# First boundary of a spectral graph kernel: six of eight banks turned by VectorE in 32x32 blocks, with the blocks moved by DMA

## Chip, cores and metric

One NeuronCore of a Trainium2 chip runs the whole program. The metric is the device time of one execution in microseconds (us), the median of three runs. TensorE is written PE in the profile, its weight loads PEld, VectorE is DVE, ScalarE is ACT, GpSimd is POOL and SyncE is SP.

## The reference

With `n = 4096` nodes and 128 features in float32, two layers share one 4096x4096 matrix `adj`:

```python
x_spec = einsum('nk,nc->kc', adj, x)                   # adj^T @ x
out0   = adj @ (exp(-evals * t)[:, None] * x_spec)
x      = layernorm(x + out0)
d      = rowsum(adj) ** -0.5
out1   = (d[:, None] * adj * d[None, :]) @ x @ W.T + b
return layernorm(x + out1)
```

## The kernel before

`adj` is read from HBM three times, once in each of three passes. A pass is 64 units. A unit is a 1 MB tile `raw` of 128 x 2048 float32 and 12 matmuls of 128x512, so there are 192 units. Every unit is split in two fp32r parts: ScalarE copies `raw` to `high` (`split_high`, lines 242 and 246), VectorE subtracts `high` from `raw` to get `low` (`split_low`, line 562). TensorE then computes three products per tile: stationary high by moving high, stationary low by moving high, and stationary high by moving `low`, which come last in the unit. `raw` has 10 buffers, `high` 6, `low` 5, so ScalarE may run up to six units ahead of TensorE and VectorE up to five. SP issues load `u` once `low` of unit `u - 10` has been written.

Pass 1 (units 0 to 63, lines 389, 394, 398) accumulates the transpose of `x_spec`, 128 features by 4096 nodes, in the eight PSUM banks of 128x512. The last two units are walked bank by bank (`last_row_bank`, lines 409, 410, 413), so that the banks end one after another.

Pass 2 (units 64 to 127, lines 429, 432, 438) wants nodes on partitions as its stationary operand. The first boundary therefore turns each bank: ScalarE copies it to SBUF (`evacuate`, line 272, buffers `evac`), TensorE transposes its four 128x128 tiles back into the same bank (`turn`, line 480), and VectorE reads the bank, times `coefs`, into `nodes` (`read_spectrum`, line 574). Group 0 of `nodes` is then split into `stat_high` (line 258) and `stat_low` (line 569), which unit 64 needs. Pass 2 goes through eight groups of `nodes`, eight units for each: group `g` is the stationary operand of units 64+8g to 71+8g, one unit for each bank. Its `stat_high` is made by ScalarE after `split_high` of unit 61+8g, its `stat_low` by VectorE after `split_low` of unit 62+8g. The first unit on a bank (64 to 71) must wait until what was in the bank has been read.

The order on each engine is written by hand. On TensorE, `turn(0)` to `turn(5)` follow banks 2 to 7 of `last_row_bank`, `turn(6)` follows unit 64 and `turn(7)` unit 65:

```python
            for k in range(2, BANKS):
                last_row_bank(k)
                turn(k - 2)
            bank_products(PASS)
            turn(6)
            bank_products(PASS + 1)
            turn(7)
```

On VectorE, the order after `split_low(64)` is `read_spectrum(0)`, `read_spectrum(1)`, `stat_low` of group 0, `read_spectrum(2)` to `(5)`, then units 65 and 66, `read_spectrum(6)`, unit 67, `read_spectrum(7)`, and units 68 on. All loads are issued by SP in the order of the units. The buffers `scaled` and `evac[2]` are idle during pass 2. Pass 3 and the second and third boundary have transposes or weight products of their own, which the change leaves as they are.

Of the kernel before, what the change touches and what calls it, by code (L numbers as in the profile page):

```python
# [5 lines left out]
def spectral_gcn_kernel(  # L6
# [4 lines left out]
    small: bass.AP,  # L11
    out: bass.AP,
):

# [18 lines left out]
    C = P  # L35
# [23 lines left out]
    HALF = GROUP // 2  # L59
    HALF_BANK = BANK // 2  # L60
    LAST_TILE = TILES - GROUP
    LAST_BANKS = [0, 4, 2, 3]

    order = [(g, k) for g in range(GROUPS - 2) for k in range(BANKS)]
# [17 lines left out]
    with ctx:  # L82
# [55 lines left out]
        evacuated = sem("evacuated")  # L138
        turned = sem("turned")
        bank_read = sem("bank_read")  # L140
        row_step = sem("row_step")
        row_pow_ready = sem("row_pow_ready")
        d_inv_ready = sem("d_inv_ready")
# [22 lines left out]

        block = ctx.enter_context(nc.Block())

        def tiles_of(g):
            return slice(g * GROUP, (g + 1) * GROUP)  # L170

# [6 lines left out]
        @block.sync  # L178
        def _(sp):
            def load_x(g):  # L180
                sp.dma_start(nodes[:, tiles_of(g), :], group_tiles(x[g * P:(g + 1) * P, :])).then_inc(x_loaded[g], 16)

            def load(u):
                if u >= RAWS:
                    sp.wait_ge(low_ready, through(u - RAWS))
                pas, s = divmod(u, PASS)
                if pas == 0:
                    source = adj[s * P:(s + 1) * P, 0:UNIT]
                else:
                    row = s if pas == 1 else order[s][0] * BANKS + order[s][1]  # L190
                    source = adj_t[row * P:(row + 1) * P, :]
                for p in range(0, pieces(u), 2 if u < SHARED else 1):
                    cols = piece_cols(u, p)
                    sp.dma_start(raw[u % RAWS][:, cols], source[:, cols]).then_inc(raw_loaded[u % RAWS][p], 16)  # L194

            def reload_x(h):
                sp.wait_ge(stat_ready, GROUPS + (h + 1) * GROUPS // HALVES)
                groups = slice(h * GROUPS // HALVES, (h + 1) * GROUPS // HALVES)
                sp.dma_start(nodes.rearrange("p (g m) c -> p g (m c)", g=GROUPS)[:, groups, :],
                             x.rearrange("(g p) n -> p g n", p=P)[:, groups, :]).then_inc(x_back[h], 16)  # L200

            load(0)
            load(1)
            sp.dma_start(nodes[:, 1:GROUP, :], x[0:P, C:GROUP * C].rearrange("p (m c) -> p m c", m=GROUP - 1))\
                .then_inc(x_loaded[0], 16)
            for u in range(2, UNITS):
                if u < PASS and u % BANKS == 4 and u // BANKS + 1 < GROUPS:
                    load_x(u // BANKS + 1)
                if u == SMALL:
                    sp.dma_start(small_sb[:, :], small).then_inc(small_loaded, 16)  # L210
                if u == PASS + LAST:
                    reload_x(0)
                if u == PASS + LAST + RAWS:
                    reload_x(1)
                load(u)
            for k in range(BANKS - 1):
                sp.wait_ge(result_ready, k + 1)
                cols = slice(k * GROUP * C, (k + 1) * GROUP * C)
                sp.dma_start(group_tiles(out[:, cols]), nodes[:, tiles_of(k), :]).then_inc(stored, 16)
            sp.wait_ge(last_normed, 1)  # L220
            first = LAST_TILE + HALF
            sp.dma_start(out[:, first * C:TILES * C].rearrange("p (m c) -> p m c", m=HALF),
                         nodes[:, first:TILES, :]).then_inc(stored, 16)
            sp.wait_ge(stored, 16 * (BANKS + 1))

        @block.scalar
        def _(act):
# [32 lines left out]
            def evacuate(c):  # L260
                pas, k = divmod(c, BANKS)
                if pas == 2:
                    act.wait_ge(products_done, ends[k] + 1)
                elif pas == 1:
                    act.wait_ge(products_done, PASS + LAST + k + 1)
                elif k % HALF_BANKS == HALF_BANKS - 1:
                    act.wait_ge(products_done, PASS - HALVES + k // HALF_BANKS + 1)
                else:
                    act.wait_ge(bank_done, k - k // HALF_BANKS + 1)
                if c >= EVACS:  # L270
                    act.wait_ge(turned, c - EVACS + 1)
                act.activation(evac[c % EVACS][:, :], psum[k][:, :], ACT.Copy).then_inc(evacuated, 1)  # L272

            def evacuate_first_half():
                act.wait_ge(half_done, 1)
                act.wait_ge(turned, 3 * BANKS - EVACS)
                for h in range(2):
                    cols = slice(h * HALF_BANK, (h + 1) * HALF_BANK)
                    act.activation(evac[(3 * BANKS - 1) % EVACS][:, cols], psum[BANKS - 1][:, cols], ACT.Copy)\
                        .then_inc(half_evacuated, 1)  # L280

            def scale(g):
# [35 lines left out]
                    stat_high_part(u // BANKS + 1)  # L318

            split_high(PASS)  # L320
            evacuate(0)
            evacuate(1)
            evacuate(2)
            stat_high_part(GROUPS)
            evacuate(3)
            evacuate(4)
            evacuate(5)
            split_high(PASS + 1)
            evacuate(6)
            evacuate(7)  # L330
            for u in range(PASS + 2, PASS + LAST + HIGHS):
                split_high(u)
                if u % BANKS == 5 and u // BANKS + 1 < 2 * GROUPS:
                    stat_high_part(u // BANKS + 1)
# [38 lines left out]
        def _(pe):  # L373
# [42 lines left out]
            def bank_products(u, between=None):  # L416
# [2 lines left out]
                G = pas * GROUPS + g  # L419
                if k == 0:  # L420
                    pe.wait_ge(stat_ready, G + 1)
                if g == 0:
                    pe.wait_ge(bank_read, (pas - 1) * BANKS + k + 1)
                s_high, s_low = stat_high[G % STATS], stat_low[G % STATS]
                a_high, a_low = high[u % HIGHS], low[u % LOWS]
# [38 lines left out]
            def weigh_tile(m):  # L464
                cols = slice(m * P, (m + 1) * P)
                return pe.matmul(psum[LAST_BANKS[m]][:, cols],
                                 evac[(3 * BANKS - 1) % EVACS][:, cols], w_t_sb[:, :], start=True, stop=True)

            def weigh_first_half():
                pe.wait_ge(layer_added, 5)  # L470
# [3 lines left out]

            def turn(c):
                k = c % BANKS
                pe.wait_ge(evacuated, c + 1)
                for m in range(GROUP):
                    cols = slice(m * P, (m + 1) * P)
                    mm = pe.transpose(psum[k][:, cols], evac[c % EVACS][:, cols], identity[:, :])  # L480
                mm.then_inc(turned, 1)

            def weigh(c):
                k = c % BANKS
                pe.wait_ge(evacuated, c + 1)
                for m in range(GROUP):
                    cols = slice(m * P, (m + 1) * P)
                    mm = pe.matmul(psum[k][:, cols], evac[c % EVACS][:, cols], w_t_sb[:, :], start=True, stop=True)  # L488
                mm.then_inc(turned, 1)

            pe.wait_ge(constants_ready, 4)
            for u in range(PASS - HALVES):
                row_products(u)
            last_row_bank(0)
            last_row_bank(1)
            for k in range(2, BANKS):
                last_row_bank(k)
                turn(k - 2)
            bank_products(PASS)
            turn(6)  # L500
            bank_products(PASS + 1)
            turn(7)
            for u in range(PASS + 2, PASS + LAST):
                bank_products(u)

            bank_products(PASS + LAST)
# [41 lines left out]
        def _(dve):  # L548
# [16 lines left out]
            def stat_low_part(G):  # L565
# [3 lines left out]
                dve.tensor_tensor(stat_low[G % STATS][:, :, :], source,  # L569
                                  stat_high[G % STATS][:, :, :].bitcast(fp32), ALU.subtract).then_inc(stat_ready, 1)  # L570

            def read_spectrum(k):
                dve.wait_ge(turned, k + 1)
                dve.tensor_tensor(nodes[:, tiles_of(k), :], group_tiles(psum[k][:, :]), per_tile(coefs, k), ALU.mult)\
                    .then_inc(bank_read, 1)

            def add_residual(k):
                if k % HALF_BANKS == 0:
                    dve.wait_ge(x_back[k // HALF_BANKS], 16)
                dve.wait_ge(turned, BANKS + k + 1)  # L580
                rows = nodes[:, tiles_of(k), :]
                dve.tensor_tensor(rows, group_tiles(psum[k][:, :]), rows, ALU.add).then_inc(bank_read, 1)

# [32 lines left out]
                last.then_inc(layer_added, 1)  # L616

            def layer(k):
                dve.wait_ge(turned, 2 * BANKS + k + 1)
                add_layer(k)  # L620
                dve.wait_ge(layer_added, k + 1)
                if k:
# [7 lines left out]
                    .then_inc(half_scales, 1)  # L630

            def close_tile(m):
                rest = evac[(3 * BANKS - 1) % EVACS][:, m * C:(m + 1) * C]
                dve.tensor_tensor(rest, psum[1][:, m * C:(m + 1) * C], rest, ALU.add).then_inc(half_evacuated, 1)

            def half_stats(h):
# [36 lines left out]

            dve.wait_ge(coefs_ready, 1)
            split_low(PASS)
            read_spectrum(0)
            read_spectrum(1)
            stat_low_part(GROUPS)
            for k in range(2, 6):
                read_spectrum(k)  # L680
            split_low(PASS + 1)
            split_low(PASS + 2)
            read_spectrum(6)
            split_low(PASS + 3)
            read_spectrum(7)
            split_low(PASS + 4)
            split_low(PASS + 5)
            for u in range(PASS + 6, PASS + LAST + LOWS):
                split_low(u)
                G = u // BANKS  # L690
                if u % BANKS == 6 and G + 1 < 2 * GROUPS:
                    stat_low_part(G + 1)
# [127 lines left out]
```

## Time and profile before

| what | value |
|---|---|
| median of three runs | 555.39 us (555.34 to 555.58) |
| the profiled execution's own time | 555.46 us |
| its span, first to last instruction | 553.7 us |
| TensorE busy | 541.9 us, 98% |
| VectorE busy | 498.5 us, 90% |
| ScalarE busy | 435.3 us, 79% |
| moved by DMA | 208.19 MB, mean 376 GB/s |
| mean granted TensorE clock | 0.997 |

The profiled execution lasts 1.8 us longer than its span (launch and end), and lies 0.07 us above the median. Busy time of TensorE is modelled, since matmuls overlap: a 128x512 matmul is shown with some 0.39 us, yet one starts every 0.23 us.

### The profile page before, as it was taken

Reading aid. Unit: us, or ns where it says so; the run is one execution under the profiler, and the core shown is the slowest. Engines: PE = TensorE matmul, PEld = TensorE weight load, DVE = VectorE, ACT = ScalarE, POOL = GpSimd, SP = SyncE. Lnnn points to the kernel's source line nnn. Section 1 sums busy time; section 2 is a strip of 40 time slices with the busy share of each in tenths; the row PEclk is TensorE's granted clock in tenths of the full one; section 3 lists DMA queues with packets and bytes.
Section 4 is the critical chain, followed back from the end, with each engine's and each line's share of the span. In section 5 each row is a group of like instructions: output and inputs, shape, how many; then the busy total and the mean of one; then the engine's idle time right before and its main releaser. Section 6 shows DMA issues by size and latency. Waiting matters only on the chain.

```text
span 553.7 us, 6560 instructions
## 1 busy us (share of the span) xinstructions
PE 541.9 (98%) x2444; PEld 448.0 (81%) x2444; DVE 498.5 (90%) x474; ACT 435.3 (79%) x422; POOL 50.7 (9%) x26
## 2 busy tenths in 40 slices
PE   6999999999999999999999999999999999999995
PEld 4877888888888888888888888788888888888885
DVE  4979889889897899998888888998999999999997
ACT  6878878878875997777777777879888879889675
POOL 0000000000000000500000000220121120220353
PEclk9999999999999999999999999999999999999998
DMA  8999999999999999999999999998999999997012
GB/s 334 415 418 421 420 420 419 419 418 422 418 422 421 421 422 421 420 421 421 422 419 423 414 421 414 413 351 324 368 401 420 391 367 407 368 378 296 0 68 85
DMA packets 32911, 208.19 MB, mean 376 GB/s; under 512 B 3568, under 2 KB 4208, under 8 KB 9328
## 3 DMA queue, kind: packets, MB, share of 16 engines
q1 hardware_dynamic: 32016, 206.01, 91.6%
q10 hardware_dynamic: 864, 1.77, 0.8%
q8 instruction: 19, 0.31, 0.2%
q14 instruction: 12, 0.10, 0.0%
HBM read 205.67 MB, written 2.10 MB: 375 GB/s over the span
## 4 chain that ended last, share of the span: by engine, by line
PE 90%; DMA 6%; DVE 2%; issue 1%; ACT 0%; SPq 0%; POOLq 0%; POOL 0%; ACTq 0%; DVEq 0%
PE bank L438 21%; PE bank L429 21%; PE bank L432 21%; PE bank L398 8%; PE bank L394 8%; PE bank L389 8%; DMA raw<-in_adj_dram 6%; PE bank L480 1%; DVE low L562 1%; PE bank L488 1%; PE bank L413 0%; PE bank L409 0%; PE bank L410 0%; ACT high L242 0%; SPq L194 0%
## 5 line engine op out<-in xcount | busy, mean ns | idle before, releaser
L562 DVE TENSOR_TENSOR low<-raw,high 128x2048 fp32r<-128x2048 f32 (+2 forms) x202 | 436.8, 2184 | 39.0 <-ACT high L242 17.5
L246 ACT ACTIVATE high<-raw 128x2048 fp32r<-128x2048 f32 x128 | 242.5, 1914 | 54.6 <-PE bank L438 54.1
L242 ACT ACTIVATE high<-raw 128x2048 fp32r<-128x2048 f32 (+2 forms) x74 | 124.8, 1687 | 32.7 <-DMA raw<-in_adj_dram 32.0
L438 PE MATMUL bank<-low,stat_high 128*128 128x512 f32 x508 | 137.4, 392 | 0.0
L429 PE MATMUL bank<-high,stat_low 128*128 128x512 f32 x508 | 136.2, 390 | 0.0
L432 PE MATMUL bank<-high,stat_high 128*128 128x512 f32 x508 | 135.9, 389 | 0.0
L432 PEld LDWEIGHTS bank<-high,stat_high 128*128 128x128 f32 x508 | 95.4, 188 | 20.0
L429 PEld LDWEIGHTS bank<-high,stat_low 128*128 128x128 f32 x508 | 95.1, 188 | 19.9
L438 PEld LDWEIGHTS bank<-low,stat_high 128*128 128x128 f32 x508 | 94.3, 188 | 18.8
L389 PE MATMUL bank<-high,stat_high 128*128 128x512 f32 x248 | 69.3, 395 | 5.5 <-ACT high L242 5.5
L398 PE MATMUL bank<-low,stat_high 128*128 128x512 f32 x248 | 69.3, 395 | 0.3 <-DVE low L562 0.2
L394 PE MATMUL bank<-high,stat_low 128*128 128x512 f32 x248 | 68.9, 393 | 0.0
L539 POOL TENSOR_TENSOR rstd<-var_eps,minus_half 128x4 f32<-128x4 f32 x15 | 40.9, 2725 | 272.4 <-DVE var_eps L592 272.4
L389 PEld LDWEIGHTS bank<-high,stat_high 128*128 128x128 f32 x248 | 47.2, 191 | 15.8 <-issue 5.8
L398 PEld LDWEIGHTS bank<-low,stat_high 128*128 128x128 f32 x248 | 46.8, 190 | 11.4 <-DVE low L562 1.8
L394 PEld LDWEIGHTS bank<-high,stat_low 128*128 128x128 f32 x248 | 47.1, 190 | 9.9
L536 POOL TENSOR_TENSOR row_pow<-row_safe,minus_half 128x32 f32<-128x32 f32 x1 | 7.4, 7422 | 224.5 <-DVE row_safe L707 224.5
L297 ACT ACTIVATE nodes<-nodes,shift,rstd 128x128 f32<-128x128 f32 x62 | 25.5, 482 | 3.0 <-DVE shift L596 2.1
L272 ACT ACTIVATE evac<-bank 128x512 f32<-128x512 f32 x23 | 13.6, 595 | 16.5 <-PE bank L438 11.1
L287 ACT ACTIVATE scaled<-nodes,d_shift,d_rstd 128x128 f32<-128x128 f32 x32 | 13.1, 483 | 3.0 <-DVE d_shift L601 3.0
L242 ACT ACTIVATION_READ_ACCUMULATOR high<-raw 128x1 f32 x74 | 13.6, 183 | 0.0
L587 DVE BATCH_NORM_STATS2 stats<-nodes 128x6 f32<-128x128 f32 x60 | 13.0, 280 | 0.1
(64 smaller groups left out, 136.9 us busy)
## 6 DMA issues: line engine op xcount, KB each, us to landing
raw<-in_adj_t_dram SPq DMA_DIRECT2D x128, 1024.0 KB, 10.1
raw<-in_adj_dram SPq DMA_DIRECT2D x56, 1024.0 KB, 21.2
raw<-in_adj_dram SPq DMA_DIRECT2D x12, 512.0 KB, 13.0
nodes<-in_x_dram SPq DMA_DIRECT2D x2, 1024.0 KB, 11.6
nodes<-in_x_dram SPq DMA_DIRECT2D x7, 256.0 KB, 21.4
out_dram<-nodes SPq DMA_DIRECT2D x7, 256.0 KB, 2.0
raw<-in_adj_dram ACTq DMA_DIRECT2D x2, 512.0 KB, 8.6
raw<-in_adj_dram SPq DMA_DIRECT2D x2, 256.0 KB, 3.4
```

What stands on the lines that cost most here:

```text
L242: act.activation(high[u % HIGHS][:, cols], raw[u % RAWS][:, cols], ACT.Copy, accum_out=row_parts[:, tile:tile + 1, h * HALF_BANKS + p])\
L246: act.activation(high[u % HIGHS][:, cols], raw[u % RAWS][:, cols], ACT.Copy)\
L272: act.activation(evac[c % EVACS][:, :], psum[k][:, :], ACT.Copy).then_inc(evacuated, 1)
L297: last = act.activation(rows, rows, ACT.Identity, bias=shift[:, c, m:m + 1], scale=rstd[:, c, m:m + 1])
L389: pe.matmul(psum[h * HALF_BANKS + q][:, :], s_high, a_high[:, cols], start=(tile == 0), stop=False)
L394: pe.matmul(psum[h * HALF_BANKS + q][:, :], s_low, a_high[:, cols], start=False, stop=False)
L398: mm = pe.matmul(psum[h * HALF_BANKS + q][:, :], s_high, a_low[:, cols], start=False, stop=False)
L429: pe.matmul(psum[k][:, :], s_low[:, m, :], a_high[:, cols], start=(g == 0 and m == 0), stop=False)
L432: pe.matmul(psum[k][:, :], s_high[:, m, :], a_high[:, cols], start=False, stop=False)
L438: mm = pe.matmul(psum[k][:, :], s_high[:, m, :], a_low[:, cols], start=False, stop=(g == GROUPS - 1 and m == GROUP - 1))
L539: pool.tensor_tensor(rstd[:, c, :], var_eps[:, c, :], minus_half[:, 0:GROUP], ALU.pow)\
L562: dve.tensor_tensor(low[u % LOWS][:, cols], raw[u % RAWS][:, cols], high[u % HIGHS][:, cols].bitcast(fp32), ALU.subtract).then_inc(low_rea ...
```

## The change

Banks 0 and 1 go as before. Banks 2 to 7 no longer use ScalarE's evacuation, nor TensorE's transpose. VectorE reads each of them from PSUM with one `transpose` instruction of 128x512, which turns every 32x32 block in place of its partition quadrant and writes the result to the bank's group of `nodes`. SP then moves the blocks to their partitions with 16 DMAs for a bank, each of 32 partitions by 128 values (16 KB, rows of 512 B), into `scaled` (even groups) or `evac[2]` (odd groups), in between the loads. `read_spectrum` of these banks waits for the DMAs, reads SBUF instead of PSUM, writes in runs of 32 values, and is made later: after `split_low` of unit 59+8g. The first unit on such a bank waits for the block turn alone. ScalarE's `split_high(65)` follows `stat_high` of group 0 directly.

```diff
+    TURNED = 2
+    BLOCK = 32
+    QUADS = P // BLOCK
+        def turn_number(c):
+            return c if c < TURNED else c - BANKS + TURNED
+        def evac_of(c):
+            return evac[turn_number(c) % EVACS]
+        def moved(g):
+            place = scaled.rearrange("p m c -> p (m c)") if g % 2 == 0 else evac[EVACS - 1]
+            return place.rearrange("p (q f) -> p q f", q=QUADS)
+        def moves_through(g):
+            return 16 * QUADS * QUADS * ((g - TURNED) // 2 + 1)
...
+            def move_blocks(g, a):
+                sp.wait_ge(blocks_turned, g - TURNED + 1)
+                if g >= TURNED + 2:
+                    sp.wait_ge(bank_read, g - 1)
+                turned_rows = nodes[:, tiles_of(g), :].rearrange("p m c -> p (m c)")
+                for q in range(QUADS):
+                    sp.dma_start(moved(g)[a * BLOCK:(a + 1) * BLOCK, q, :],
+                                 turned_rows[q * BLOCK:(q + 1) * BLOCK, a * P:(a + 1) * P])\
+                        .then_inc(blocks_moved[g % 2], 16)
...
+                if u in range(PASS + TURNED * BANKS - QUADS, PASS + LAST) and u % BANKS >= QUADS:
+                    move_blocks((u - PASS) // BANKS + 1, u % BANKS - QUADS)
...
             split_high(PASS)
-            evacuate(0)
-            evacuate(1)
-            evacuate(2)
+            for k in range(TURNED):
+                evacuate(k)
             stat_high_part(GROUPS)
-            evacuate(3)
-            evacuate(4)
-            evacuate(5)
-            split_high(PASS + 1)
-            evacuate(6)
-            evacuate(7)
-            for u in range(PASS + 2, PASS + LAST + HIGHS):
+            for u in range(PASS + 1, PASS + LAST + HIGHS):
                 split_high(u)
...
-                if g == 0:
+                if g == 0 and pas == 1 and k >= TURNED:
+                    pe.wait_ge(blocks_turned, k - TURNED + 1)
+                elif g == 0:
                     pe.wait_ge(bank_read, (pas - 1) * BANKS + k + 1)
...
-            last_row_bank(0)
-            last_row_bank(1)
-            for k in range(2, BANKS):
+            for k in range(BANKS):
                 last_row_bank(k)
-                turn(k - 2)
-            bank_products(PASS)
-            turn(6)
-            bank_products(PASS + 1)
-            turn(7)
-            for u in range(PASS + 2, PASS + LAST):
+                if k in range(2, 2 + TURNED):
+                    turn(k - 2)
+            for u in range(PASS, PASS + LAST):
                 bank_products(u)
...
+            def turn_blocks(k):
+                if k % HALF_BANKS == HALF_BANKS - 1:
+                    dve.wait_ge(products_done, PASS - HALVES + k // HALF_BANKS + 1)
+                else:
+                    dve.wait_ge(bank_done, k - k // HALF_BANKS + 1)
+                dve.transpose(nodes[:, tiles_of(k), :].rearrange("p m c -> p (m c)"),
+                              psum[k].rearrange("p (m a r) -> p a m r", m=GROUP, a=QUADS)).then_inc(blocks_turned, 1)
...
+                    dve.wait_ge(blocks_moved[k % 2], moves_through(k))
+                    dve.tensor_tensor(rows.rearrange("p m (q s) -> p q m s", q=QUADS),
+                                      moved(k).rearrange("p q (m s) -> p q m s", m=GROUP),
+                                      coefs[:, tiles_of(k)].unsqueeze(1).unsqueeze(3)
+                                      .broadcast_to([P, QUADS, GROUP, BLOCK]), ALU.mult).then_inc(bank_read, 1)
...
             split_low(PASS)
+            turn_blocks(2)
             read_spectrum(0)
+            turn_blocks(3)
+            stat_low_part(GROUPS)
             read_spectrum(1)
-            stat_low_part(GROUPS)
-            for k in range(2, 6):
-                read_spectrum(k)
+            turn_blocks(4)
+            turn_blocks(5)
             split_low(PASS + 1)
-            split_low(PASS + 2)
-            read_spectrum(6)
-            split_low(PASS + 3)
-            read_spectrum(7)
-            split_low(PASS + 4)
-            split_low(PASS + 5)
-            for u in range(PASS + 6, PASS + LAST + LOWS):
+            turn_blocks(6)
+            turn_blocks(7)
+            for u in range(PASS + 2, PASS + LAST + LOWS):
                 split_low(u)
+                if u % BANKS == 3 and TURNED <= u // BANKS + 1 - GROUPS < GROUPS:
+                    read_spectrum(u // BANKS + 1 - GROUPS)
```

## Rows read from the trace of the kernel before

**Rows 1.** The page: the chain that ended last, clock and DMA in 40 slices.

```profile
PEclk9999999999999999999999999999999999999998
DMA  8999999999999999999999999998999999997012
...
PE 90%; DMA 6%; DVE 2%; issue 1%; ACT 0%; SPq 0%; POOLq 0%; POOL 0%; ACTq 0%; DVEq 0%
```

**Rows 2.** The chain in order of time, 176 to 200 us: start, length, piece.

```profile
180.52 0.44 PE bank L480 x4
...
186.60 0.92 PE bank L429 x4
...
189.79 0.94 PE bank L429 x4
...
192.57 0.44 PE bank L480 x4
193.00 0.93 PE bank L429 x4
...
195.76 0.91 PE bank L429 x4
...
198.48 0.91 PE bank L429 x4
```

**Rows 3.** Timeline of PE at the boundary, and one weight load of unit 67: start, length.

```profile
180.13 0.39 PE L413 MATMUL bank<-low,stat_high 128*128 128x512 f32 x1
180.36 0.60 PE L480 MATMUL bank<-identity,evac 128*128 128x128 f32 x4
...
181.26 0.39 PE L413 MATMUL bank<-low,stat_high 128*128 128x512 f32 x1
...
197.19 0.87 PEld L438 LDWEIGHTS bank<-low,stat_high 128*128 128x128 f32 x4
```

**Rows 4.** Timeline of DVE, 165 to 260 us.

```profile
174.63 2.29 DVE L562 TENSOR_TENSOR low<-raw,high 128x2048 fp32r<-128x2048 f32 x1 [0.16 <-ACT high L246]
181.00 0.69 DVE L574 TENSOR_TENSOR nodes<-bank,coefs 128x512 f32<-128x512 f32 x1 [4.08 <-PE bank L480]
...
182.74 0.68 DVE L569 TENSOR_TENSOR stat_low<-nodes,stat_high 128x512 fp32r<-128x512 f32 x1
...
195.05 6.69 DVE L562 TENSOR_TENSOR low<-raw,high 128x2048 fp32r<-128x2048 f32 x3
```

**Rows 5.** Timeline of ACT at the boundary.

```profile
181.72 0.63 ACT L258 ACTIVATE stat_high<-nodes 128x512 fp32r<-128x512 f32 x1 [0.56 <-DVE nodes L574]
...
187.20 7.33 ACT L246 ACTIVATE high<-raw 128x2048 fp32r<-128x2048 f32 x4
```

**Rows 6.** SP's load issued at 197.4 us (unit 78), and its landing.

```profile
L194 SPq DMA_DIRECT2D raw<-in_adj_t_dram x1: 328/328/328, 197.4 to 197.4; - x1
...
DMA to landing us min/median/max: 10.0/10.0/10.0
```

**Rows 7.** Timeline of ACT in pass 1, where each load is awaited.

```profile
98.10 1.92 ACT L242 ACTIVATE high<-raw 128x2048 fp32r<-128x2048 f32 x1 [0.48 <-DMA raw<-in_adj_dram]
101.27 1.92 ACT L242 ACTIVATE high<-raw 128x2048 fp32r<-128x2048 f32 x1 [1.16 <-DMA raw<-in_adj_dram]
103.75 1.92 ACT L242 ACTIVATE high<-raw 128x2048 fp32r<-128x2048 f32 x1 [0.48 <-DMA raw<-in_adj_dram]
...
108.76 1.92 ACT L242 ACTIVATE high<-raw 128x2048 fp32r<-128x2048 f32 x1 [0.52 <-DMA raw<-in_adj_dram]
111.64 1.92 ACT L242 ACTIVATE high<-raw 128x2048 fp32r<-128x2048 f32 x1 [0.87 <-DMA raw<-in_adj_dram]
```

**Rows 8.** The page: DMA issues, KB each, median us to landing.

```profile
nodes<-in_x_dram SPq DMA_DIRECT2D x7, 256.0 KB, 21.4
...
small_sb<-in_small_dram SPq DMA_DIRECT2D x1, 144.5 KB, 21.2
```

More of the change, by code:

```diff
@@ L140, in spectral_gcn_kernel @@
         bank_read = sem("bank_read")
+        blocks_turned = sem("blocks_turned")
+        blocks_moved = [sem(f"blocks_moved{z}") for z in range(2)]
         row_step = sem("row_step")
@@ L265, in evacuate @@
                     act.wait_ge(products_done, PASS + LAST + k + 1)
-                elif k % HALF_BANKS == HALF_BANKS - 1:
-                    act.wait_ge(products_done, PASS - HALVES + k // HALF_BANKS + 1)
-                else:
[L269 to L272, printed above, removed]
+                else:
+                    act.wait_ge(bank_done, k + 1)
+                if c == BANKS:
+                    act.wait_ge(bank_read, BANKS)
+                if turn_number(c) >= EVACS:
+                    act.wait_ge(turned, turn_number(c) - EVACS + 1)
+                act.activation(evac_of(c)[:, :], psum[k][:, :], ACT.Copy).then_inc(evacuated, 1)
             def evacuate_first_half():
                 act.wait_ge(half_done, 1)
-                act.wait_ge(turned, 3 * BANKS - EVACS)
+                act.wait_ge(turned, turn_number(3 * BANKS - 1) - EVACS + 1)
                 for h in range(2):
                     cols = slice(h * HALF_BANK, (h + 1) * HALF_BANK)
-                    act.activation(evac[(3 * BANKS - 1) % EVACS][:, cols], psum[BANKS - 1][:, cols], ACT.Copy)\
+                    act.activation(evac_of(3 * BANKS - 1)[:, cols], psum[BANKS - 1][:, cols], ACT.Copy)\
                         .then_inc(half_evacuated, 1)
@@ L466, in weigh_tile @@
                 return pe.matmul(psum[LAST_BANKS[m]][:, cols],
-                                 evac[(3 * BANKS - 1) % EVACS][:, cols], w_t_sb[:, :], start=True, stop=True)
+                                 evac_of(3 * BANKS - 1)[:, cols], w_t_sb[:, :], start=True, stop=True)
             def weigh_first_half():
@@ L476, in turn @@
                 k = c % BANKS
-                pe.wait_ge(evacuated, c + 1)
+                pe.wait_ge(evacuated, turn_number(c) + 1)
                 for m in range(GROUP):
                     cols = slice(m * P, (m + 1) * P)
-                    mm = pe.transpose(psum[k][:, cols], evac[c % EVACS][:, cols], identity[:, :])
+                    mm = pe.transpose(psum[k][:, cols], evac_of(c)[:, cols], identity[:, :])
                 mm.then_inc(turned, 1)
@@ L484, in weigh @@
                 k = c % BANKS
-                pe.wait_ge(evacuated, c + 1)
+                pe.wait_ge(evacuated, turn_number(c) + 1)
                 for m in range(GROUP):
                     cols = slice(m * P, (m + 1) * P)
-                    mm = pe.matmul(psum[k][:, cols], evac[c % EVACS][:, cols], w_t_sb[:, :], start=True, stop=True)
+                    mm = pe.matmul(psum[k][:, cols], evac_of(c)[:, cols], w_t_sb[:, :], start=True, stop=True)
                 mm.then_inc(turned, 1)
@@ L570, in stat_low_part @@
                                   stat_high[G % STATS][:, :, :].bitcast(fp32), ALU.subtract).then_inc(stat_ready, 1)
-            def read_spectrum(k):
-                dve.wait_ge(turned, k + 1)
-                dve.tensor_tensor(nodes[:, tiles_of(k), :], group_tiles(psum[k][:, :]), per_tile(coefs, k), ALU.mult)\
-                    .then_inc(bank_read, 1)
+            def turn_blocks(k):
[5 more added lines that the diff above has]
+                              psum[k].rearrange("p (m a r) -> p a m r", m=GROUP, a=QUADS)).then_inc(blocks_turned, 1)
+            def read_spectrum(k):
+                rows = nodes[:, tiles_of(k), :]
+                if k < TURNED:
+                    dve.wait_ge(turned, k + 1)
+                    dve.tensor_tensor(rows, group_tiles(psum[k][:, :]), per_tile(coefs, k), ALU.mult)\
+                        .then_inc(bank_read, 1)
+                else:
+                    dve.wait_ge(blocks_moved[k % 2], moves_through(k))
[3 more added lines that the diff above has]
+                                      .broadcast_to([P, QUADS, GROUP, BLOCK]), ALU.mult).then_inc(bank_read, 1)
             def add_residual(k):
@@ L579, in add_residual @@
                     dve.wait_ge(x_back[k // HALF_BANKS], 16)
-                dve.wait_ge(turned, BANKS + k + 1)
+                dve.wait_ge(turned, turn_number(BANKS + k) + 1)
                 rows = nodes[:, tiles_of(k), :]
@@ L618, in layer @@
             def layer(k):
-                dve.wait_ge(turned, 2 * BANKS + k + 1)
+                dve.wait_ge(turned, turn_number(2 * BANKS + k) + 1)
                 add_layer(k)
@@ L632, in close_tile @@
             def close_tile(m):
-                rest = evac[(3 * BANKS - 1) % EVACS][:, m * C:(m + 1) * C]
+                rest = evac_of(3 * BANKS - 1)[:, m * C:(m + 1) * C]
                 dve.tensor_tensor(rest, psum[1][:, m * C:(m + 1) * C], rest, ALU.add).then_inc(half_evacuated, 1)
```

## Prediction

> **What bounds the kernel now.** I read the chain that ended last first: TensorE holds 90% of it, the DMA 6%, and all else 3% or less [rows 1]. The DMA part is the start. In order of time the chain is an unbroken run of TensorE pieces through the boundary [rows 2]. So TensorE sets the end, at the full clock in every slice around here [rows 1], and a microsecond taken from it there is a microsecond of the total, provided that ScalarE, VectorE and the loads keep up. The same chain gives its pitch: a unit takes 198.48 - 195.76 = 2.72 us, one bank's three closing matmuls a quarter of it, 0.68, and a `turn` 0.44 more, from 180.52 for the first of the eight to 192.57 for the last [rows 2]. Next come the timelines of VectorE and ScalarE, since work moves onto the first and off the second, and last the loads: the DMA engines are full in nearly every slice up to the second boundary [rows 1], so whatever the blocks' DMAs cost pushes later loads back.
>
> **What goes from TensorE.** Six of eight turns. Four stand ahead of unit 64: 4 x 0.44 = 1.76 us, so its piece begins at 186.60 - 1.76 = 184.84. The other two follow units 64 and 65. From 186.60 to 195.76 three units take 9.16 us with them [rows 2], and 3 x 2.72 = 8.16 without: 1.00 us. **Sum: 2.76 us**, if nothing new makes TensorE wait.
>
> **What VectorE does in place of it.** No block transpose is in the trace. The nearest row is a 128x512 pass from PSUM, 0.69 us [rows 4]. I take T = 0.69 for it. Below that I see nothing to expect, as no 128x512 pass in these rows is shorter than 0.68, and a shorter one would only widen a margin. Above, a 4-byte element might need two passes of the array, 2 x 0.69 less a start, some 1.2 us, or one per byte, for which the nearest row is the pass over four times the elements, 2.29 [rows 4]. I lean to 0.69, being the row of the same elements and the same memory; both others stay as bounds.
>
> VectorE has been idle since 174.63 + 2.29 = 176.92, and `low` of unit 64 is done [rows 4]. In the new order:
> - Bank 2 ends at 180.13 + 0.39 = 180.52 [rows 3]. Its block turn runs from 180.55 to 181.24. TensorE's `turn(0)` ends at 180.36 + 0.60 = 180.96 [rows 3], so `read_spectrum(0)`, which began at 181.00 before [rows 4], now ends at 181.87.
> - ScalarE's `stat_high` takes 0.63 [rows 5], to 182.53. Bank 3 ends at 181.26 + 0.39 = 181.65 [rows 3]; its block turn fills VectorE's wait, to 182.50. `stat_low` takes 0.68 [rows 4], to 183.24. Unit 64 wants it at about 184.6.
> - From here VectorE is never idle. Back to back a `split_low` costs 6.69/3 = 2.23 [rows 4], 0.06 less than alone, hence a 128x512 pass 0.63. Read 1: 183.87. Block turns 4 and 5: 185.13. `low` of 65: 187.36. Block turns 6 and 7: 188.62. `low` of 66: 190.85.
>
> TensorE wants `low` of unit u 1.43 us after that unit's piece begins (weight load at 197.19, unit at 195.76 [rows 2, 3]). Unit 65: 184.84 + 2.72 + 1.43 = 188.99 against 187.36. Unit 66: 191.71 against 190.85, **the narrowest place, 0.86 us**. After it VectorE gains 0.49 a unit. So T may be 0.69 + 0.86/6 = 0.83 before TensorE waits at all. Queued behind each late block turn are the `low` of 65 and 66, and TensorE alone waits for those. At T = 1.23 the same list (the turn of bank 3 now outlasts its cover) ends at 193.98, 2.27 late. At T = 2.29 it is 6 x 1.60 - 0.06 - 0.86 = 8.7 late.
>
> **What ScalarE does.** It loses six evacuations and starts unit 65 at 182.5, with 1.83 a unit in a row (7.33/4 [rows 5]): unit 66 is ready at 186.2, where VectorE asks at 188.6. No cost. Later `stat_high` of group 2, behind `split_high(77)`, waits for `read_spectrum(2)`. That read comes at about 211.6, ScalarE stands some 3 us behind its wait, and TensorE reaches unit 78 at 184.84 + 14 x 2.72 = 222.9, so its buffers cover it.
>
> **What moves.** Six `read_spectrum`, 0.63 each in a row, leave the boundary for one in each group. Unit 75's `low` ends at 190.85 + 9 x 2.23 + 0.63 = 211.6. A group of VectorE is then 8 x 2.23 + 2 x 0.63 = 19.1 against TensorE's 21.76. Its writes in runs of 32 I price at nothing extra; at twice the time there would still be 2 us over in a group. It is covered.
>
> **What the DMAs cost.** 16 DMAs of 16 KB for a bank, 96 in all, go through the queue of the loads. SP issues a load in 0.33 us [rows 6]; four small ones in front of each of four loads are some 1.3 us, under VectorE's 2.23, and their waits are met long before. Behind them stand loads. Landing is what counts. Load 78 is issued at 197.36 and lands 10.0 later, at 207.4 [rows 6]; the queue, not the issue, sets that, and eight more loads take 20 us (pitch about 2.5; 2.48 in pass 1 [rows 7]). Let e be what a bank's 16 DMAs take of the stream. The last blocks of group g land at 207.4 + 20(g - 2) + (g - 1)e. TensorE wants the next `low`, of unit 76, at 184.84 + 12 x 2.72 + 1.43 = 218.9, so the blocks at 218.9 - 2.29 - 0.69 = 215.9, and 21.76 later for each further group. Group 2 allows e = 8.5, group 7, the tightest, (324.7 - 307.4)/6 = 2.88. Below that VectorE and ScalarE may wait for blocks, TensorE doesn't.
>
> No row shows such a DMA. By bytes: 256 KB of `x` stretch a load's interval from 2.48 to 3.17 us, 0.69 [rows 7, 8]. By rows: `small`, 128 rows of 1156 B, stretches one to 2.88, 0.40 [rows 7, 8], thus 3.1 ns a row, and 512 rows make 1.6. By DMAs: if all of those 0.40 were the price of a DMA, 16 make 6.4. I take 1.6, as short rows are what these have most in common with `small`, and keep 0.69 and 6.4.
>
> At this place the Trainium skill (DMA: Bandwidth & Descriptors, section Bandwidth) speaks against the change: transfers under 64 KB are dominated by their descriptors, with 0.68 us for a 4 KB one in its table. If each block DMA held the queue for that long, an estimate from the page would be 10.9 us a bank, and the time some 600 us; no row here shows a DMA that small.
>
> **Forecast.** Everything hidden: 555.46 - 2.76 = 552.70 for the profiled execution, whose time lies 0.07 above the median, so **552.6 us**. Own range 552.2 to 553.5, the upper end for T near 1.0 (6 x 0.31 - 0.86, 1.0 us of waiting). Chance 0.70.
>
> **Rivals.**
> - *VectorE becomes the bound for two units* (T near 1.2). For it: the margin is 0.86 us over six instructions of unseen length. Against: all of VectorE's rows go by elements. TensorE waits 2.27, and the gain is 0.49: 554.9. Chance 0.12, of which 0.03 stays a gain over 0.2%.
> - *The same, one pass per byte* (T = 2.29): 8.7 - 2.8 = 5.9 slower, 561.3. Slower than before from T = 1.29, by over 0.2% from T = 1.49. Chance 0.05.
> - *The blocks' DMAs hold up the loads* (the other side, one mechanism). The place is `low` of unit 116, behind `read_spectrum(7)`. TensorE waits 6e - 17.3: the gain is undone at e = 3.35, and the kernel is 0.2% slower from e = 3.5, which is 0.22 us a DMA. At e = 6.4: 21.1 - 2.8 = 18.3 more, 573.7. For it: the engines are full already. Against: 8 units leave 1.76 us of DMA time over, and the ring of loads is well ahead by then. Chance 0.08. It is also how the skill's rule on small transfers would act.
> - *The gain is taken back elsewhere* (a wait at the second boundary, loads too late there): within 0.2%, about 555. Against: VectorE idles in every unit of late pass 2, by the same pitch of 2.72 against 2.29 [rows 2, 4], which takes up what was put off. Chance 0.05, 0.02 of it slower.
>
> **Numbers.** 0.2% is 1.1 us, about what a measurement of this kernel can tell from no change. Faster: 0.70 + 0.03 = 0.73. Within: 0.09 + 0.03 = 0.12. Slower: 0.05 + 0.08 + 0.02 = 0.15. The range goes from 552.2 to 555.1 and takes in the case T = 1.23; it leaves out the two slow cases and some of the last, 0.15.
>
> **What would show it.** L480 from 64 to 40 matmuls (24 fewer); the chain unbroken on TensorE through 184 to 195; unit 64 at 184.8 and unit 67 at 193.0; six transposes of about 0.7; VectorE without an idle gap from 182.6 to 211; ScalarE waiting once, some 3 us, for `nodes` before `stat_high` of group 2; the small DMAs landing in about 10 to 13 us. Wrong if TensorE waits for `low` at unit 65 or 66 (T over 0.83), or for `low` behind a `read_spectrum` (e over 2.9).

## The result, and the profile after

| | before | after |
|---|---|---|
| median | 555.42 us (six runs, 555.22 to 555.58) | 560.11 us (six runs, 557.73 to 561.57) |
| the profiled execution | 555.46 us, span 553.7 | 560.23 us, span 558.4 |

The kernel became slower: ratio to the kernel before 1.008, interval 1.0069 to 1.0091. Beside the 4.7 us the spread is new: 0.4 us before, 3.8 after.

At the first boundary TensorE and VectorE did what was forecast. The chain in order of time, to hold against [rows 2]:

```profile
180.52 0.44 PE bank L511 x4
181.65 0.44 PE bank L511 x4
184.86 0.91 PE bank L460 x4
...
193.02 0.91 PE bank L460 x4
```

Two turns are left, unit 64 begins at 184.86 (forecast 184.84) and unit 67 at 193.02, where it was 195.76: 2.74 us gained. The timeline of VectorE, to hold against [rows 4]:

```profile
180.56 0.72 DVE L603 STREAM_TRANSPOSE nodes<-bank 128x512 f32<-128x512 f32 x1 [3.68 <-PE bank L442]
...
182.55 0.69 DVE L595 TENSOR_TENSOR stat_low<-nodes,stat_high 128x512 fp32r<-128x512 f32 x1
...
187.16 1.30 DVE L603 STREAM_TRANSPOSE nodes<-bank 128x512 f32<-128x512 f32 x2
188.39 11.06 DVE L588 TENSOR_TENSOR low<-raw,high 128x2048 fp32r<-128x2048 f32 x5
...
210.98 0.68 DVE L614 TENSOR_TENSOR nodes<-scaled,coefs 128x512 f32<-128x512 f32 x1
...
324.35 0.69 DVE L614 TENSOR_TENSOR nodes<-evac,coefs 128x512 f32<-128x512 f32 x1 [3.70 <-DMA evac<-nodes]
```

A block turn takes 0.72 alone and 0.65 in a row. TensorE waits for none of it. But from group 3 on VectorE waits for the blocks at each read, 1.8 to 4.8 us; the last line is the wait of group 7. SP's part was forecast too short: issuing four block DMAs takes it 2.40 us, not 1.3.

```profile
191.04 2.40 SPq L226 DMA_DIRECT2D scaled<-nodes  x4
```

The loss lies 150 us later, at the second boundary. Timeline of TensorE, then of ScalarE, around it (start, length):

```profile
340.65 1.07 PE L463 MATMUL bank<-high,stat_high 128*128 128x512 f32 x4
346.37 1.12 PE L511 MATMUL bank<-identity,evac 128*128 128x128 f32 x4 [4.66 <-ACT evac L308]
347.14 2.06 PE L469 MATMUL bank<-low,stat_high 128*128 128x512 f32 x4
...
352.28 0.60 PE L511 MATMUL bank<-identity,evac 128*128 128x128 f32 x4
```

```profile
341.44 1.91 ACT L282 ACTIVATE high<-raw 128x2048 fp32r<-128x2048 f32 x1 [0.57 <-DMA raw<-in_adj_t_dram]
343.92 1.91 ACT L282 ACTIVATE high<-raw 128x2048 fp32r<-128x2048 f32 x1 [0.57 <-DMA raw<-in_adj_t_dram]
345.74 0.58 ACT L308 ACTIVATE evac<-bank 128x512 f32<-128x512 f32 x1
```

TensorE has done two thirds of unit 121 by 341.72 and wants to turn bank 0. That bank was complete with unit 120, near 340, but its evacuation stands on ScalarE behind `split_high(125)`, and the load of unit 125 lands only at 343.9. TensorE stands still for 4.66 us. Behind the pause its granted clock is lower: the four matmuls on `low` that follow the turn take 2.06 us instead of 1.18, and from this turn to the next 5.91 us pass (352.28 - 346.37) where the kernel before needs 3.21:

```profile
344.30 0.60 PE L480 MATMUL bank<-identity,evac 128*128 128x128 f32 x4
344.65 1.18 PE L438 MATMUL bank<-low,stat_high 128*128 128x512 f32 x4
...
347.51 0.60 PE L480 MATMUL bank<-identity,evac 128*128 128x128 f32 x4
```

The windows of the changed kernel (PE, PEld, DVE, ACT and POOL busy, then clock, DMA share, GB/s):

```profile
206.00:316.00 110.00, 110.00 (x487) 91.08 (x486) 96.12 (x58) 76.41 (x44) 7.42 (x1) 1.00 1.02 387
340.00:350.00 10.00, 5.34 (x19) 4.15 (x18) 9.56 (x13) 7.87 (x7) 0.00 (x0) 0.77 1.02 424
347.00:351.00 4.00, 4.00 (x12) 3.23 (x11) 3.90 (x12) 3.09 (x3) 0.58 (x1) 0.50 1.02 415
350.00:360.00 10.00, 10.00 (x47) 8.17 (x46) 9.24 (x13) 6.96 (x10) 3.00 (x1) 0.89 1.02 409
```

The granted clock behind the pause is 0.50 of full speed, 1.2 GHz; the 0.77 and 0.89 are means over it and stretches at 2.4 GHz. The account for the profiled execution: -2.74 at the first boundary, +4.66 pause, +2.70 low clock, together +4.6 of the 4.77 measured (560.23 - 555.46).

Why the load is late shows in the chain and in the first window. The kernel before moved 420 GB/s in that window and its load of unit 125 landed 10.4 us after its issue at 317.9, at 328.3:

```profile
206.00:316.00 110.00, 110.00 (x487) 91.07 (x486) 100.01 (x56) 79.88 (x46) 7.42 (x1) 1.00 1.01 420
```

```profile
L194 SPq DMA_DIRECT2D raw<-in_adj_t_dram x1: 327/327/327, 317.9 to 317.9; - x1
...
DMA to landing us min/median/max: 10.4/10.4/10.4
```

After, the chain holds this piece, and the page these DMAs (KB each, us to landing):

```profile
323.07 20.83 DMA raw<-in_adj_t_dram
```

```profile
scaled<-nodes SPq DMA_DIRECT2D x48, 16.0 KB, 14.5
```

Load 125 lands at 323.07 + 20.83 = 343.90, 15.6 us later than before, for six banks of blocks: **2.6 us a bank**, where I took 1.6. "Late" below is always this: when load 125 lands, against the 328.3 of the kernel before. The DMA share is 1.02, as full as before, but 387 GB/s instead of 420 get through.

### The profile page after: what moved, and what is told of

It is laid out like the page before. It is cut to its first block, busy times and chain, and to the rows that moved or that the text cites. A ratio compares the mean times of both kernels' runs of the same rounds, so it can differ in the third digit from the quotient of the medians.

```text
span 558.4 us, 6619 instructions
## 1 busy us (share of the span) xinstructions
PE 542.0 (97%) x2420; PEld 447.7 (80%) x2420; DVE 499.8 (89%) x480; ACT 430.9 (77%) x416; POOL 48.7 (9%) x26
## 4 chain that ended last, share of the span: by engine, by line
PE 70%; DMA 14%; DVE 6%; SPq 4%; issue 3%; ACT 2%; ACTq 0%; POOLq 0%; POOL 0%; DVEq 0%
PE bank L469 14%; PE bank L460 14%; PE bank L463 14%; PE bank L427 8%; PE bank L418 8%; PE bank L423 8%; DMA raw<-in_adj_dram 5%; DVE low L588 5%; DMA raw<-in_adj_t_dram 4%; SPq L226 3%; DMA evac<-nodes 2%; DMA scaled<-nodes 2%; ACT high L282 1%; PE bank L519 1%; SPq L218 1%
## 5 line engine op out<-in xcount | busy, mean ns | idle before, releaser
L565 POOL TENSOR_TENSOR rstd<-var_eps,minus_half 128x4 f32<-128x4 f32 x15 | 38.9, 2592 | 281.0 <-DVE var_eps L634 281.0
L294 ACT ACTIVATE stat_high<-nodes 128x512 fp32r<-128x512 f32 x15 | 9.4, 624 | 17.6 <-DVE nodes L614 16.2
L308 ACT ACTIVATE evac<-bank 128x512 f32<-128x512 f32 x17 | 10.1, 593 | 16.6 <-PE bank L469 11.8
## 6 DMA issues: line engine op xcount, KB each, us to landing
scaled<-nodes SPq DMA_DIRECT2D x48, 16.0 KB, 14.5
```

Of the source, the lines that this page charges most:

```text
L565: pool.tensor_tensor(rstd[:, c, :], var_eps[:, c, :], minus_half[:, 0:GROUP], ALU.pow)\
```

## The experiments

Four of the kernels (no block DMAs, four wide, one wide, four narrow) leave blocks in the wrong quadrants, as their expectations say. Ratios are to the kernel before. It ran beside each: 555.52 us with the first four, 555.48 with the next four, 555.85 with the last two.

**No block DMAs.**

```diff
-                    move_blocks((u - PASS) // BANKS + 1, u % BANKS - QUADS)
...
-                    dve.tensor_tensor(rows.rearrange(...), moved(k).rearrange(...), ...)
+                    dve.tensor_tensor(rows, rows, per_tile(coefs, k), ALU.mult)
```

> Leaves out the block DMAs; the six later reads multiply the turned blocks in place, so the blocks stay in their quadrants. Theory A (the block DMAs take about 2.75 us of the load stream for each bank, 16.5 us in all, and the loads are then late at the second boundary): nothing of it is left, the 2.76 us gained at the first boundary is the whole difference, 552.6 us, and TensorE has no idle time at 341 to 346 us. Rival B (VectorE's added transposes and the reads put off make VectorE or ScalarE late by the second boundary): the pause of 4.7 us stays, 559 to 560 us.

Measured 552.63 us, ratio 0.9949 (0.9935 to 0.9962). Theory A holds, and B falls: turning the blocks and putting off the reads cost nothing. TensorE and ScalarE at the second boundary of this kernel:

```profile
340.85 1.07 PE L461 MATMUL bank<-high,stat_high 128*128 128x512 f32 x4
341.75 0.60 PE L509 MATMUL bank<-identity,evac 128*128 128x128 f32 x4
```

```profile
340.14 0.60 ACT L306 ACTIVATE evac<-bank 128x512 f32<-128x512 f32 x1 [0.74 <-PE bank L467]
```

The turn begins at 341.75, so the evacuation may begin at about 341.0 and the load of unit 125, whose split stands 1.9 us ahead of it, may land at 339.1 at the latest. Against 328.3 that allows 10.8 us in all, six banks 1.8 us each.

**ScalarE's evacuations two units earlier.**

```diff
-            for u in range(PASS + 1, PASS + LAST + HIGHS):
+            for u in range(PASS + 1, PASS + LAST + HIGHS - 2):
...
-                split_high(PASS + LAST + HIGHS + k)
+                split_high(PASS + LAST + HIGHS - 2 + k)
```

> The changed kernel with all its DMAs; on ScalarE alone the first evacuation of the second boundary stands two units earlier (ahead of the split of unit 124 instead of 126). Theory A says that the pause comes from that evacuation standing behind the split of unit 125, whose load lands at 343.9 us, while its bank is ready at 341.7: with the new order it starts at 341.8, the pause and the halved clock behind it go, 552.6 to 553.5 us. Rival C (TensorE would in any case run out of split units, as the loads are 16.5 us late): the pause only moves to unit 122 to 125, 557 to 560 us.

Measured 559.53 us, ratio 1.0078 (1.0065 to 1.0091): the time is that of rival C, not the 552.6 to 553.5 of theory A. The timelines of TensorE, VectorE and ScalarE:

```profile
342.92 0.66 PE L511 MATMUL bank<-identity,evac 128*128 128x128 f32 x4 [0.28 <-ACT evac L308]
...
360.01 1.11 PE L511 MATMUL bank<-identity,evac 128*128 128x128 f32 x4 [4.10 <-ACT evac L308]
```

```profile
347.44 2.29 DVE L588 TENSOR_TENSOR low<-raw,high 128x2048 fp32r<-128x2048 f32 x1 [0.25 <-ACT high L282]
```

```profile
355.37 1.65 ACT L323 ACTIVATE scaled<-nodes,d_shift,d_rstd 128x128 f32<-128x128 f32 x4 [3.85 <-DVE d_shift L643]
```

The first turn now waits 0.28, but the same pause, with the low clock behind it, comes four evacuations later. ScalarE waits 3.85 us for the scales of group 0, which VectorE makes behind `low` of units 125 and 126, and the fifth evacuation stands behind that. So TensorE does not run out of split units, as rival C had it: it waits again for an evacuation. The place of the pause was a matter of order; the lateness was not.

**Four wide DMAs a bank, and one.**

```diff
-                for q in range(QUADS):
-                    sp.dma_start(moved(g)[a * BLOCK:(a + 1) * BLOCK, q, :],
-                                 turned_rows[q * BLOCK:(q + 1) * BLOCK, a * P:(a + 1) * P])...
+                sp.dma_start(moved(g)[:, a, :], turned_rows[:, a * P:(a + 1) * P])...
```

and in the second, once a bank:

```diff
+                    sp.dma_start(moved(g).rearrange("p q f -> p (q f)"), turned_rows)...
```

> For each bank 4 DMAs of 128 partitions by 512 B instead of 16 of 32 partitions by 512 B: the same bytes and the same 512 rows, a quarter of the DMAs. The blocks are copied without a change of quadrant, so they are left unmoved. If the 2.75 us of a bank go by rows, the load of unit 125 still lands near 344 us and the time stays at 560. If they go by the number of DMAs or by their narrowness, a bank takes 0.7 to 1.2 us, that load lands at 332 to 335 and the time is 552.6.

> For each bank one DMA of 128 partitions by 2 KB, the same bytes again, blocks left unmoved. All theories of the DMA: a bank takes about 0.7 us as the loads of x do, the load of unit 125 lands near 331.6 us, no pause, 552.6 us. If the time is above 554 the bytes themselves are at fault.

Measured 552.57 us (0.995, 0.9936 to 0.9963) and 552.80 (0.9951, 0.9936 to 0.9966). The window 206 to 316 of the first and of the second:

```profile
206.00:316.00 110.00, 110.00 (x487) 91.11 (x486) 102.94 (x62) 79.42 (x46) 7.42 (x1) 1.00 1.02 415
```

```profile
206.00:316.00 110.00, 110.00 (x487) 91.12 (x486) 102.91 (x62) 79.35 (x47) 7.42 (x1) 1.00 1.02 419
```

The load of unit 125 in the first and in the second:

```profile
L218 SPq DMA_DIRECT2D raw<-in_adj_t_dram x1: 327/327/327, 315.1 to 315.1; - x1
...
DMA to landing us min/median/max: 18.7/18.7/18.7
```

```profile
L218 SPq DMA_DIRECT2D raw<-in_adj_t_dram x1: 328/328/328, 315.3 to 315.3; - x1
...
DMA to landing us min/median/max: 17.2/17.2/17.2
```

It lands at 333.8 and at 332.5, 5.5 and 4.2 us late: 0.9 us a bank for four wide DMAs, 0.7 for one. Rows of 512 B as such are cheap: the first has the same 512 rows a bank as the changed kernel. Left are the number of DMAs and their 32 partitions.

**Four narrow DMAs a bank.**

```diff
+                sp.dma_start(moved(g)[a * BLOCK:(a + 1) * BLOCK, :, :],
+                             turned_rows[a * BLOCK:(a + 1) * BLOCK, :].rearrange("p (q f) -> p q f", q=QUADS))...
```

> For each bank 4 DMAs of 32 partitions by 2 KB (64 KB each): as few as in the wide variant, as narrow as in the changed kernel, blocks left unmoved. If the price of a bank (2.6 us) goes by the number of DMAs: about 1 us, 389 GB/s in the stretch 206 to 316 us rises to 415 or more, no pause, 552.6 us. If it goes by narrowness (32 partitions only): below 400 GB/s, the pause stays, 556 to 560 us.

Measured 559.41 us (556.02 to 560.29), ratio 1.0063 (1.0043 to 1.0082). Its window, and TensorE and ScalarE at the second boundary:

```profile
206.00:316.00 110.00, 110.00 (x487) 91.06 (x487) 97.79 (x59) 76.97 (x46) 7.42 (x1) 1.00 1.02 390
```

```profile
344.84 0.66 PE L510 MATMUL bank<-identity,evac 128*128 128x128 f32 x4 [3.09 <-ACT evac L307]
```

```profile
342.39 1.91 ACT L281 ACTIVATE high<-raw 128x2048 fp32r<-128x2048 f32 x1 [0.56 <-DMA raw<-in_adj_t_dram]
```

A quarter of the DMAs, rows of 2 KB, and the load of unit 125 still lands at 342.4: (342.4 - 328.3)/6 = 2.3 us a bank. **It is the narrowness.** Whether the number of DMAs adds a little is not shown: the 96 DMAs of the changed kernel cost 2.6 us a bank there, 2.9 with ScalarE's other order (load 125 issued at 324.6, landed 20.8 later) and 2.2 in the kernel before (next), so 2.3 lies within their spread. SP's issue time is not the cause either: for the blocks it fell from 2.4 us a unit to 0.5. The profiled execution was the fastest of six; its pause of 3.09 us was not followed by a lower clock (turn 0.66, not 1.12). The other five took 2.5 to 4.3 us longer, at a mean granted clock of 0.992 to 0.994 against 0.998; they have no profile, but a stretch at the lower clock fits both.

**The DMAs alone, in the kernel before.**

```diff
+                if u in range(PASS + 2 * BANKS - 4, PASS + LAST) and u % BANKS >= 4:
+                    move_blocks((u - PASS) // BANKS + 1, u % BANKS - 4)
```

> The kernel before, all eight banks turned by TensorE, with the 96 block DMAs added as dead weight at the same places of SP's queue (into scaled and evac[2], where nobody reads them). Theory A: they alone make the loads 15 to 16 us late at the second boundary; the load of unit 125 lands near 344 us, its split holds ScalarE's evacuation until 345.8, and bank 0 is ready at 344.5, so TensorE pauses 1 to 2 us and may fall to the lower clock for some us: 556.5 to 560 us. Rival (the DMAs cost only together with VectorE's transposes and the late reads): 555.4.

Measured 556.77 us (ten runs, 555.28 to 557.38), ratio 1.0021 (1.0012 to 1.003). The DMAs cost time by themselves, 1.3 us. The profiled run was the fastest of the ten. It shows the lateness without the pause:

```profile
341.35 1.92 ACT L262 ACTIVATE high<-raw 128x2048 fp32r<-128x2048 f32 x1 [0.57 <-DMA raw<-in_adj_t_dram]
```

The load is 13.0 us late (2.2 us a bank), but TensorE comes to this place some 2.5 us later than in the changed kernel, at 344.10, and the evacuation is done at 343.75, just in time. That the slower nine pause there is inferred, for they have no profile; their mean granted clocks, 0.996 to 0.999, show no long stretch at the lower clock.

**Four banks by VectorE instead of six.**

```diff
-    TURNED = 2
+    TURNED = 4
```

(with the orders on ScalarE and VectorE to match: banks 2 and 3 evacuated, turned and read as before)

> Four banks (0 to 3) turned by TensorE and four (4 to 7) by VectorE with 64 block DMAs. Theory A: 4 x 0.44 = 1.76 us and the tails of two turns, 1.9 us in all, are gained at the first boundary; the loads are late by 4 x 2.6 = 10.4 us instead of 15.6, the load of unit 125 lands near 338.7 and its split is done at 340.6, before bank 0 is ready at about 342.6, so no pause: 553.5 us. Rival (any block DMAs in this number lead to the pause): 557 us or more.

Measured 553.37 us (553.23 to 553.82), ratio 0.9964 (0.9952 to 0.9977). ScalarE:

```profile
338.68 1.92 ACT L284 ACTIVATE high<-raw 128x2048 fp32r<-128x2048 f32 x1 [0.57 <-DMA raw<-in_adj_t_dram]
340.63 0.60 ACT L312 ACTIVATE evac<-bank 128x512 f32<-128x512 f32 x1
```

The load of unit 125 was forecast for 338.7 and landed there, 10.4 us late; so 2.6 us a bank holds with another number of banks, and below the limit of 10.8 us nothing is lost.

**Over HBM: narrow out, wide back.**

```diff
+                for q in range(QUADS):      # blocks_to_dram, one bank
+                    sp.dma_start(place_of(g).rearrange("(a j) (q c) -> j a q c", a=QUADS, q=QUADS)[:, :, q, :],
+                                 turned_rows[q * BLOCK:(q + 1) * BLOCK, :].rearrange("j (a c) -> j a c", a=QUADS))...
...
+                sp.dma_start(moved(g).rearrange("p q f -> p (q f)"), place_of(g))...      # blocks_back
```

> All six banks turned by VectorE and moved right, but over HBM: for each bank 4 DMAs of 32 partitions out to a scratch tensor and one of 128 partitions by 2 KB back, 30 DMAs instead of 96, with twice the bytes. If the price goes by the number of DMAs, a bank takes 1.7 to 1.9 us (0.7 for the bytes each way and 0.3 to 0.5 for the narrow ones), the load of unit 125 lands at 339 to 340, no pause, 552.6 to 553 us. If it goes by bytes or narrowness, over 2.2 us a bank and a pause: 556 us or more.

Measured **552.93 us** (552.63 to 553.15), ratio 0.9952 (0.9939 to 0.9966): the whole computation, and faster than both kernels. Its window, its load of unit 125 (the second of the two in the row, issued at 316.1, with the longest landing), and its first evacuation of the second boundary:

```profile
206.00:316.00 110.00, 110.00 (x487) 91.10 (x486) 101.83 (x60) 79.45 (x47) 7.42 (x1) 1.00 1.02 419
```

```profile
L220 SPq DMA_DIRECT2D raw<-in_adj_t_dram x2: 581/1132/1684, 314.4 to 316.1; - x2
...
DMA to landing us min/median/max: 19.8/20.2/20.6
```

```profile
340.36 0.60 ACT L321 ACTIVATE evac<-bank 128x512 f32<-128x512 f32 x1 [0.74 <-PE bank L482]
```

ScalarE waits for TensorE again, not for a load. The load lands at 336.7, 8.4 us late: 1.4 us a bank for the two ways together, within the limit. With the 0.7 of a wide DMA for the way back, 0.7 is left for four narrow ones outward, no more than a wide one takes.

**Over HBM: wide out, narrow back.**

```diff
+                sp.dma_start(place_of(g), turned_rows)...
...
+                for a in range(QUADS):
+                    sp.dma_start(moved(g)[a * BLOCK:(a + 1) * BLOCK, :, :],
+                                 place_of(g).rearrange("(q j) (a c) -> j q a c", a=QUADS, q=QUADS)[:, :, a, :])...
```

> The variant over HBM with the two ways exchanged: for each bank one DMA of 128 partitions by 2 KB out, four of 32 partitions (rows of 512 B) back, blocks moved right. It tells on which side a narrow DMA is dear. If it is the writing side (32 partitions of SBUF as destination): the stretch 206 to 316 us shows 405 GB/s or less, the load of unit 125 lands at 342 or later, a pause, 555 to 560 us. If narrow DMAs are dear only from SBUF to SBUF, or on the reading side: 415 GB/s or more and 552.9 us, as in the variant with the narrow DMAs outward.

Measured 562.38 us, ratio 1.0119 (1.0104 to 1.0134). Window and ScalarE:

```profile
206.00:316.00 110.00, 110.00 (x487) 91.09 (x486) 95.87 (x58) 76.16 (x45) 7.42 (x1) 1.00 1.02 395
```

```profile
345.57 1.91 ACT L295 ACTIVATE high<-raw 128x2048 fp32r<-128x2048 f32 x1 [0.59 <-DMA raw<-in_adj_t_dram]
```

The load is 17.3 us late, 2.9 a bank; with some 0.7 for the wide way out, four narrow writes into SBUF cost 2.2, against the 0.7 of the same four shapes outward. Here they also read HBM in pieces of 512 B, but the four narrow DMAs of 2 KB rows within SBUF, which don't, cost 2.3 as well. So **it is the writing side: 32 partitions of SBUF as destination**.

**The blocks issued by GpSimd.**

```diff
-                    sp.dma_start(moved(g)[a * BLOCK:(a + 1) * BLOCK, q, :], ...
+                    pool.dma_start(moved(g)[a * BLOCK:(a + 1) * BLOCK, q, :], ...
```

> The changed kernel with the same 96 block DMAs issued by GpSimd instead of SP, so that SP issues loads alone and the blocks do not stand in the queue of the loads. If what costs is the time of the DMA engines (or of the side that they write to): still under 400 GB/s in 206 to 316 us, loads late by some 15 us, 556 to 561 us. If it is SP's issue time or the shared queue: 420 GB/s and 552.6 us.

Measured 558.39 us, ratio 1.0047 (1.003 to 1.0064), in the range named for the engines, but not for that reason: 405 GB/s and loads 10 us late lie between the two forecasts. Window, ScalarE and SP's last store:

```profile
206.00:316.00 110.00, 110.00 (x487) 91.09 (x486) 102.66 (x62) 81.22 (x47) 38.72 (x65) 1.00 1.02 405
```

```profile
338.39 1.92 ACT L270 ACTIVATE high<-raw 128x2048 fp32r<-128x2048 f32 x1 [0.56 <-DMA raw<-in_adj_t_dram]
```

```profile
548.85 0.33 SPq L246 DMA_DIRECT2D out_dram<-nodes  x1
```

The loads are 10.1 us late, 1.7 a bank, just inside the limit, and TensorE doesn't pause. So the same 96 narrow writes cost less than the 2.2 to 2.9 us a bank from SP: the destination is not the whole price, and how the issuer comes in is not shown. But the last store is issued at 548.85 and the span ends at 556.4, 7.5 us later; in the changed kernel the same store is issued at 556.20 and the span ends at 558.4, 2.2 us later. What fills the 5.3 us is GpSimd's closing DRAIN, in this run and, below it, in the changed kernel (durations in ns, start in us):

```profile
L89 POOLq DRAIN  x1: 8696/8696/8696, 547.5 to 547.5; - x1
```

```profile
L89 POOLq DRAIN  x1: 834/834/834, 554.9 to 554.9; - x1
```

It ends at 547.5 + 8.7 = 556.2, and the program's last semaphores follow it. What it waits for is not shown. Without the 5.3 us this would be a 553 us kernel too.

## Why the prediction was wrong

- **What TensorE loses: right.** 2.74 us against 2.76, and 552.63 us measured without the DMAs against 552.6.
- **What VectorE does in place of it: right.** T was 0.65 to 0.72 against 0.69. Nobody waited for it.
- **What moves: right in itself.** The reads of groups 3 to 7 wait for blocks 1.8 to 4.8 us and ScalarE with them, as an e near 2.6 makes them, and TensorE has no gap before 341.7.
- **"What the DMAs cost", the term e: mis-sized.** I priced rows, by the rows of `small`, and took 1.6; the runs give 2.6 for the narrow DMAs (2.2 to 2.9 over four kernels) and show that the 512 rows themselves are cheap (0.9 with four wide DMAs). None of my three measures (bytes, rows, number) was the right one. It is mainly the width of the destination. The issue time of four block DMAs was too low as well, 1.3 us for 2.4, but the four narrow DMAs show that it hardly matters.
- **The limit of e, 2.88: wrong.** I looked for the tightest place among the reads of pass 2. It lay behind them. The lateness adds up over all six banks and meets ScalarE's order at the second boundary, where an evacuation stands behind `split_high(125)`; there the limit is 1.8. With 2.88, e = 2.6 would have been harmless. With the limit at 1.8, beside a price taken at 1.6, the rival would have deserved far more than a chance of 0.08.
- **The price of a wait: too low.** I counted a pause at its own length. Here 4.66 us of idle time drew a stretch at the lower clock after it that cost 2.70 us.
- The rival that decided, "the blocks' DMAs hold up the loads", had the right sign and mechanism, with the wrong place and size. The last rival named the place ("a wait at the second boundary, loads too late there"), but was argued away with VectorE's idle time and held within 0.2%, with a chance of 0.05. The wait was on ScalarE.

The rule of the Trainium skill that I weighed (DMA: Bandwidth & Descriptors, section Bandwidth: under 64 KB descriptors dominate) points the right way but not to this cause: narrow DMAs of 64 KB cost 2.3 us a bank, wide ones of the same size 0.9. Nearer is a page that I had not applied, SBUF — State Buffer, section Door 1: partitions 0 to 31 reach 8 of the 16 DMA ports, so such a transfer has half the bandwidth. The traces agree in direction for the writing side. In size they go beyond it: half of 420 GB/s would make 256 KB an estimated 1.25 us, and the runs with SP as issuer show 2.2 to 2.9, nearer to a quarter.

What stays open: why the factor is that large; why the same DMAs cost less when GpSimd issues them; why the same kernel spreads over 3.8 us, though its fastest run (557.73 us) has a mean granted clock of 0.996 and the other five 0.992 to 0.993, as a stretch at the lower clock would make it; and what GpSimd's closing DRAIN waits for.

## What to carry to other kernels

Where the DMA engines are full, price a small DMA by how much of the machine it keeps from the big ones: a move into 32 partitions took 2.2 to 2.9 us a bank of the stream here, where the bytes are worth 0.6. Follow the lateness it adds to the place where it is largest, which is the end of the stretch and not the stretch itself, and read there what stands in order behind a late load on each engine. If blocks must change partitions, let the narrow side be HBM and write SBUF 128 partitions wide; that turned a loss of 0.8% into a gain of 0.5%.

## What the runs showed of the hardware

- VectorE's 32x32 transpose of 128x512 float32 from PSUM took 0.65 to 0.72 us, like a plain pass over the same elements [rows 4].
- 256 KB moved into SBUF beside full loads held them up by 2.6 us as 16 DMAs of 32 partitions (2.2 to 2.9 in the other kernels with the same DMAs), by 2.3 as four of 32 partitions, and by 0.7 to 0.9 as one or four of 128 partitions (landing of load 125, over six banks). Four DMAs out of 32 partitions of SBUF into HBM held them up by 0.7, four from HBM into 32 partitions of SBUF by 2.2, the wide DMA of the other way taken off at 0.7.
- After TensorE's pauses of 4.66, 4.10 and 5.53 us (the changed kernel, the other order, narrow back) the granted clock was 0.50 for a stretch, and from that turn to the next TensorE lost 2.7, 1.4 and 2.8 us against the 3.2 at full clock; after 3.09 us (four narrow) it stayed at 1.00.
- The block DMAs issued by GpSimd landed in 7.0 to 8.4 us (medians) against 14.5 to 15.0 from SP's queue, and held the loads up by 1.7 us a bank against 2.2 to 2.9. GpSimd's closing DRAIN took 8.7 us against 0.8, and the program ended 5.3 us later after its last store.
